# Macaron layer on 8 cores: warm-up products on a constant, the output projection in plain fp32, and one load moved

## The edit

- The warm-up products take the launch's constant 1.0 with stride 0 for both operands, in plain fp32 and with 128 columns. They wait for nothing, and the wait for the identity moves to the first `turn_x`. Their number goes from 9 and 4 to 10 and 2.
- `out_proj` is two plain fp32 products (one for each half of the tokens) of `ya_dims` and `wa_raw`. `ya_hi` and `ya_lo` give way to one copy `keep_ya` on ScalarE, and the output projection's columns of the attention weights are no longer split.
- The load of sequence 1 goes into the queue one expert later (n == 2).
- The cost table of `plan()` and the places in `TURN` are new, so steps move within the orders of all four engines. At the start, for example, ScalarE's `x_hi` of the first sequence goes ahead of the second weight piece, and TensorE's `up_proj` goes ahead of `logits`.

```diff
-WARM_UP = (9, 4)
-WARM_MATMUL = (0.42, 0.215)
+WARM_UP = (10, 2)
+WARM_MATMUL = (0.43, 0.3)
...
-    "logits": "4 30 183 220",
+    "logits": "5 32 185 213",
...
-    "split_first_hi": "1 2",
-    "split_first_lo": "3 4",
-    "split_gate_hi": "3",
+    "split_first_hi": "1 4",
+    "split_first_lo": "3 5",
+    "split_gate_hi": "2",
...
-    "x_hi": "4 20 28 51 112 130",
-    "x_lo": "5 47 67 128 205 251",
+    "x_hi": "3 23 26 51 112 129",
+    "x_lo": "4 50 62 127 204 247",
...
             for n in range(1, NE):
                 sp.dma_start(w_raw[:, ORDER[n], 0:2], experts[ORDER[n]][:, 0:2]).then_inc(w_loaded[n + 1], 16)
                 load_down(n - 1)
-                if n == 1:
+                if n == 2:
                     load_x(1)
...
-                s.copy(wa_hi[:], wa_raw[:]).then_inc(wa_hi_done, 1)
+                s.copy(wa_hi[:], wa_raw[:, 0:QKV]).then_inc(wa_hi_done, 1)
...
-            def ya_high(b):
+            def keep_ya(b):
                 act.wait_ge(yaT_done, b + 1)
-                s.copy(ya_hi[:], ps_of("turn_ya", b)[:, 0:SEQ]).then_inc(yahi_done, 1)
+                if b:
+                    act.wait_ge(wo_done, b)
+                read_bank(s.copy(ya_dims[:], ps_of("turn_ya", b)[:, 0:SEQ]), "turn_ya", b)
...
-            def ya_low(b):
-                dve.wait_ge(yahi_done, b + 1)
-                read_bank(v.tensor_tensor(ya_lo[:], ps_of("turn_ya", b)[:, 0:SEQ], ya_hi[:].bitcast(F32), ALU.subtract), "turn_ya", b)
-
...
-            pe.wait_ge(ident_made, 1)
 
             def warm_up(k):
 
 
+                ones = nc.const_aps.tensor(1.0, (P, P), F32)
                 for _ in range(WARM_UP[k]):
-                    t_.matmul(work_ps[-1][:].rearrange("p (n c) -> p n c", n=4), ident_r[:],
-                              ident_r[:].rearrange("p (n c) -> p n c", n=1).broadcast_to((P, 4, P)), start=True, stop=True)
+                    t_.matmul(work_ps[-1][:, 0:P], ones, ones, start=True, stop=True)
...
             def turn_x(l):
+                if l == 0:
+                    pe.wait_ge(ident_made, 1)
                 bank_free(pe, "turn_x", l)
...
             def out_proj(b):
-                pe.wait_ge(yahi_done, b + 1)
+                pe.wait_ge(att_loaded, 16)
+                bank_used(pe, "turn_ya", b)
                 bank_free(pe, "out_proj", b)
-                tile = [(ps_of("out_proj", b)[:, j * P:(j + 1) * P], slice(j * P, (j + 1) * P)) for j in range(SUB)]
-                for j, (o, q) in enumerate(tile):
-                    t_.matmul(o, ya_hi[:, q], wa_hi[:, QKV:], start=j == 0, stop=False)
-                    t_.matmul(o, ya_hi[:, q], wa_lo[:, QKV:], start=False, stop=False)
-                bank_used(pe, "turn_ya", b)
-                for j, (o, q) in enumerate(tile):
-                    ins = t_.matmul(o, ya_lo[:, q], wa_hi[:, QKV:], start=False, stop=j == SUB - 1)
+                for j in range(SUB):
+                    ins = t_.matmul(ps_of("out_proj", b)[:, j * P:(j + 1) * P], ya_dims[:, j * P:(j + 1) * P], wa_raw[:, QKV:],
+                                    start=True, stop=True)
                 ins.then_inc(wo_done, 1)
```

More of the change, by code:

```diff
@@ L186 @@
                "up_proj": ".705", "down_proj": ".896", "last_down": ".448", "project": ".67", "turn_k": ".18", "turn_q": ".35",
-               "turn_m": ".24", "scores": ".232", "mix": ".238", "turn_v": ".36", "values": "1.48", "more_values": "1.48", "turn_o": ".4",
-               "turn_ya": ".2", "out_proj": ".66"},
-    "scalar": {"load_table": ".2", "split_hi": ".51", "split_first_hi": ".31", "split_gate_hi": ".1", "split_att_hi": ".38",
+               "turn_m": ".24", "scores": ".232", "mix": ".238", "turn_v": ".36", "values": "1.43", "more_values": "1.43", "turn_o": ".4",
+               "turn_ya": ".2", "out_proj": ".448"},
+    "scalar": {"load_table": ".2", "split_hi": ".51", "split_first_hi": ".31", "split_gate_hi": ".1", "split_att_hi": ".26",
                "x_hi": ".26", "gate_tanh": ".12", "silu": ".49", "keep_qkv": ".33 .36 .12", "place_v": ".9", "place_k": ".36 .37 .37 .37",
[2 rows of a table removed]
[2 rows of a table added]
                "moments": ".095 .066 .18", "normed": ".26p .258p", "x_lo": ".334", "join_two": ".101", "gate_max": ".1r", "less_max": ".09r",
@@ L209 @@
 SELF = 0.11
-HANDOVER = {("ya_lo", "out_proj"): -0.14, ("x_lo", "project"): -0.14, ("x_lo", "logits"): 0.08, ("x_lo", "gate_proj"): -0.17, ("stats", "moments"): 0.02, ("normed", "turn_x"): 0.19, ("compare", "lower"): 0.2, ("weights", "collect"): 0.2, ("collect", "collect"): 0.0, ("score_max", "row_max"): 0.2,
+HANDOVER = {("x_lo", "project"): -0.14, ("x_lo", "logits"): 0.08, ("x_lo", "gate_proj"): -0.17, ("stats", "moments"): 0.02, ("normed", "turn_x"): 0.19, ("compare", "lower"): 0.2, ("weights", "collect"): 0.2, ("collect", "collect"): 0.0, ("score_max", "row_max"): 0.2,
             ("newton", "scale_heads"): 0.18}
 TABLE_LOAD = 1.3
-LOADED = {"x": (3.1, 8.8), "small": 5.4, "expert": (5.0, 5.8, 7.1, 9.9, 11.4, 12.6, 14.0, 15.3, 16.7, 17.8), "att": 19.0}
+MODE_CHANGE = 0.1
+LOADED = {"x": (3.1, 10.3), "small": 5.4, "expert": (5.0, 5.8, 7.1, 9.3, 11.4, 12.6, 14.0, 15.3, 16.7, 17.8), "att": 19.0}
 def plan():
@@ L235, in plan @@
     step(G, "make_ident", at=0.6)
-    step(T, "warm_up", 0, after=[("make_ident",)])
+    step(T, "warm_up", 0, at=0.85)
     step(G, "make_ranks", after=[("make_ident",)])
@@ L341, in attention @@
         step(T, "turn_ya", b, after=[("combine", b)])
-        step(S, "ya_hi", b, after=[("turn_ya", b), last("out_proj", b - 1)])
-        step(V, "ya_lo", b, after=[("ya_hi", b)], frees_bank=("turn_ya", b))
-        step(T, "out_proj", b, after=[("ya_hi", b), ("ya_lo", b)])
+        step(S, "keep_ya", b, after=[("turn_ya", b), last("out_proj", b - 1)], frees_bank=("turn_ya", b))
+        step(T, "out_proj", b, after=[("keep_ya", b)])
         step(V, "add_att", b, after=[("out_proj", b)], frees_bank=("out_proj", b))
@@ L416, in plan @@
     order = {T: [], V: [], S: [], G: []}
-    table = None
+    table, by_columns = None, False
     unmet = {k: len(needs[k]) + (follows[k] is not None) for k in needs}
@@ L447, in plan @@
             table = new_table(k) or table
+            if e == T and (k[0] in ("values", "more_values")) != by_columns:
+                t += MODE_CHANGE
+                by_columns = not by_columns
         lasts, port = doing[e][1].pop(0)
@@ L514, in macaron @@
         wa_raw = sb("wa_raw", [P, QKV + DIM])
-        wa_hi, wa_lo = sb("wa_hi", [P, QKV + DIM], F32R), sb("wa_lo", [P, QKV + DIM], F32R)
+        wa_hi, wa_lo = sb("wa_hi", [P, QKV], F32R), sb("wa_lo", [P, QKV], F32R)
         ident_r = sb("ident_r", [P, P], F32R)
@@ L556, in macaron @@
         rden = sb("rden", [P, 16, HPS])
-        ya_hi, ya_lo = sb("ya_hi", [P, SEQ], F32R), sb("ya_lo", [P, SEQ], F32R)
+        ya_dims = sb("ya_dims", [P, SEQ])
         x_loaded, small_loaded, att_loaded, x_stored = ([sem(f"x_loaded{b}") for b in range(BATCH)], sem("small_loaded"),
@@ L582, in macaron @@
         values_done, v_gated = sem("values_done"), sem("v_gated")
-        ya_done, yaT_done, yahi_done, wo_done = sem("ya_done"), sem("yaT_done"), sem("yahi_done"), sem("wo_done")
+        ya_done, yaT_done, wo_done = sem("ya_done"), sem("yaT_done"), sem("wo_done")
         dve_self, pool_self = sem("dve_self"), sem("pool_self")
@@ L898, in _ @@
                     "gate_tanh": gate_tanh, "silu": silu, "keep_qkv": keep_qkv, "place_v": place_v, "place_k": place_k, "unmask_k": unmask_k, "place_q": place_q, "place_m": place_m,
-                    "exp": exp, "keep_o": keep_o, "ya_hi": ya_high}
+                    "exp": exp, "keep_o": keep_o, "keep_ya": keep_ya}
             for step, args in PLAN["scalar"]:
@@ L942, in split_att_lo @@
                 dve.wait_ge(wa_hi_done, 1)
-                v.tensor_tensor(wa_lo[:], wa_raw[:], wa_hi[:].bitcast(F32), ALU.subtract).then_inc(wa_lo_done, 1)
+                v.tensor_tensor(wa_lo[:], wa_raw[:, 0:QKV], wa_hi[:].bitcast(F32), ALU.subtract).then_inc(wa_lo_done, 1)
             def stats(l):
@@ L1269, in _ @@
                     "denominators": denominators, "normalise": normalise, "times_lambda": times_lambda, "combine": combine,
-                    "ya_lo": ya_low, "add_att": add_att}
+                    "add_att": add_att}
             for step, args in PLAN["vector"]:
```

## The program it belongs to

```python
x = x + 0.5 * moe(layernorm(x))        # E = 8, top 2, hidden 256, silu(x @ w_gate[e]) * (x @ w_up[e]) @ w_down[e]
x = x + attention(layernorm(x))        # 16 query heads, 4 key heads of 8; rotary; two softmaxes per head,
                                       # y = [a1 - lp*a2, a1 + lp*a2];  return y @ Wo.T
x = x + 0.5 * moe(layernorm(x))
```

## The kernel as it stood

| | before |
|---|---|
| median time of the slowest core | 144.91 us |
| the profiled execution: its own time / the span in its profile | 144.77 / 143.1 us |
| spans of the 8 cores | 142.2 to 143.1 us |
| granted TensorE clock, lowest and highest core | 0.999, 1.0 |
| TensorE busy (matmul / weight load) | 137.2 us (96%) / 122.5 us (86%) |
| VectorE, ScalarE, GpSimd busy | 118.1 us (83%), 80.6 us (56%), 23.8 us (17%) |
| down projection, L1352, 284 matmul records | 35.8 us busy |
| warm-up, L1283, 13 matmul records | 5.4 us busy |
| TensorE idle until GpSimd made the identity (L665) | 1.6 us |
| low part of the attention output, L1252, 2 subtractions | 0.8 us busy |

### One profiled run, no edit

One profiled execution on the slowest core, in us unless ns is written; L12 is line 12 of the kernel. 1 busy time (PEld: TensorE's weight loads), 2 busy tenths in 40 slices (PEclk: granted clock), 3 DMA queues, 4 the chain that ended last, 5 costly groups with the idle time before them and its releaser, 6 DMA issues.

```text
span 143.1 us, 3261 instructions; the slowest of 8 cores (142.2 to 143.1 us)
## 1 busy us (share of the span) xinstructions
PE 137.2 (96%) x1145; PEld 122.5 (86%) x1145; DVE 118.1 (83%) x387; ACT 80.6 (56%) x160; POOL 23.8 (17%) x87
## 2 busy tenths in 40 slices
PE   5999999999999999879999999999999999999993
PEld 4689999998999999666569687666999999999992
DVE  0588899999999999999999997533988989569493
ACT  4247645123987734899999897994323145330310
POOL 3100189934400400140004000100000100000000
DMA  4799810000000000000000000000000000001001
GB/s 65 157 284 302 280 40 0 2 5 0 0 0 7 0 2 0 5 0 0 0 0 5 2 0 0 5 0 0 5 0 0 2 0 5 2 0 41 0 0 37
DMA packets 4144, 4.48 MB, mean 31 GB/s; under 512 B 544, under 2 KB 3104, under 8 KB 4128
## 3 DMA queue, kind: packets, MB, share of 16 engines
q1 hardware_dynamic: 4128, 4.27, 10.9%
HBM read 4.01 MB, written 0.26 MB: 30 GB/s over the span
## 4 chain that ended last, share of the span: by engine, by line
PE 68%; DVE 17%; DMA 5%; issue 4%; SPq 2%; ACT 2%; POOL 1%; DVEq 0%
PE bank L1352 16%; PE bank L1465 6%; DMA w_raw<-in_experts_dram 5%; PE bank L1324 4%; PE bank L1287 4%; PE bank L1289 4%; PE bank L1325 4%; PE bank L1288 4%; PE bank L1329 4%; DVE mx L1195 3%; PE bank L1448 3%; DVE x_sb L1093 3%; PE bank L1452 3%; PE bank L1468 2%; PE bank L1449 2%
## 5 line engine op out<-in xcount | busy, mean ns | idle before, releaser
L1352 PE MATMUL bank<-w_raw,hid 128*128 128x128 f32 x284 | 35.8, 276 | 0.0
L1352 PEld LDWEIGHTS bank<-w_raw,hid 128*128 128x128 f32 x284 | 33.7, 192 | 0.0
L1070 DVE TENSOR_TENSOR hid<-act_g,bank 128x512 f32<-128x512 f32 x36 | 24.2, 683 | 7.1 <-PE bank L1289 6.9
L827 ACT ACTIVATE act_g<-bank 128x512 f32<-128x512 f32 x27 | 16.1, 610 | 18.2 <-PE bank L1329 17.8
L1195 DVE TENSOR_REDUCE mx<-bank 128x4 f32<-128x512 f32 (+1 forms) x40 | 25.4, 683 | 0.5 <-PE bank L1435 0.2
L880 ACT ACTIVATE probs<-bank 128x512 f32<-128x512 f32 x48 | 25.0, 599 | 0.3 <-PE bank L1452 0.2
L1287 PE MATMUL bank<-x_hi,w_hi 128*128 128x256 f32 x72 | 21.1, 293 | 0.0
L1289 PE MATMUL bank<-x_lo,w_hi 128*128 128x256 f32 x72 | 20.2, 280 | 0.0
L1288 PE MATMUL bank<-x_hi,w_lo 128*128 128x256 f32 x72 | 20.2, 280 | 0.0
L1324 PE MATMUL bank<-x_hi,w_hi 128*128 128x256 f32 x72 | 19.7, 296 | 0.3 <-ACT x_hi L813 0.2
L1325 PE MATMUL bank<-x_hi,w_lo 128*128 128x256 f32 x72 | 18.5, 280 | 0.0
(11 more groups left out here) (165 smaller groups left out, 248.7 us busy)
## 6 DMA issues: line engine op xcount, KB each, us to landing
w_raw<-in_experts_dram SPq DMA_DIRECT2D x8, 256.0 KB, 7.2
w_raw<-in_experts_dram SPq DMA_DIRECT2D x11, 128.0 KB, 6.9
x_sb<-in_x_dram SPq DMA_DIRECT2D x2, 128.0 KB, 4.2
wa_raw<-in_att_w_dram SPq DMA_DIRECT2D x1, 176.0 KB, 8.4
out_dram<-x_sb SPq DMA_DIRECT2D x1, 128.0 KB, 2.1
out_dram<-x_sb SPq DMA_DIRECT2D x2, 64.0 KB, 1.6
small<-in_small_dram SPq DMA_DIRECT2D x1, 28.0 KB, 4.0
```

Source lines behind the costliest of these rows:

```text
L827: read_bank(s.activation(act_g[:, c % 3, :], ps_of("gate_proj", c)[:], ACT.Silu), "gate_proj", c)
L1070: read_bank(v.tensor_tensor(hid[:, c % 4, :], act_g[:, c % 3, :], ps_of("up_proj", c)[:], ALU.mult), "up_proj", c)
L1352: ins = t_.matmul(down_of(c, j), hid[:, c % 4, tokens], w_raw[:, e, 2, h * P:(h + 1) * P], start=h == 0, stop=h == 1)
```

## Measured

New time over old: 0.987, so faster.

| | before | after |
|---|---|---|
| median time of the slowest core | 144.96 us (6 runs, 144.66 to 145.14) | 143.12 us (7 runs, 142.76 to 143.22) |
| ratio after / before, 95% interval | | 0.987 (0.9855 to 0.9885) |
| span in the profile, slowest core | 143.1 us | 141.4 us |
| spans of the 8 cores | 142.2 to 143.1 us | 140.2 to 141.4 us |
| granted TensorE clock, lowest and highest core | 0.999, 1.0 | 1.0, 1.0 |

The kernel is 1.84 us faster, 1.3%. That is a small change, but far outside the scatter of the runs.

What follows compares the result with a forecast made beforehand. TensorE was taken to bound the kernel, busy for most of the span. Gains of 0.4 us (start) and 0.42 us (output projection) made 0.8 us, 144.9 to 144.1 us, with 8 chances in 10 for 143.2 to 144.9 us.

Steps and rivals of the forecast that it cites:

- the term for the output projection: TensorE's output projection: two plain fp32 products, 0.45 us, replace six fp32r products, 0.66 us; 0.42 us less in all.
- the term for the start: First real product on TensorE: x_hi cast before the second weight piece, gate_proj perhaps 0.6 us earlier, 0.4 us counted.
- The step that failed: New order of steps elsewhere than the places priced: may cost or give some tenths, counted as nothing.
- given back at up_proj: Start of TensorE's work: up_proj then needs the second weight piece, so 0.4 us is counted of perhaps 0.6 us.
- The wait near 12 us: TensorE's gap at 12.05 us: loading sequence 1 later brings the weight piece forward 0.43 us, so the start's gain stays.
- Two VectorE subtractions less: VectorE loses two subtractions with the new output projection; little of that is on the path, counted as nothing.
- The rival: Warm-up with 2 products after the transposes leaves TensorE's clock low: about 2 us lost, 146.1 us; no separate chance given.

## Afterwards

### Why the prediction was wrong

The direction was right, and so was the term for the output projection; the term for the start was near in size, by luck. The sum was 0.8 us where 1.84 us was measured, and 143.12 us fell just below the range.

**The cause of the outcome.** Of the 1.84 us, about 0.8 us comes from two neighbouring steps of GpSimd. In the kernel before, two casts that fill the unused columns of the query tiles ran right behind the GpSimd power of the third layernorm, at 32.34 us. At 32.42 us VectorE started the two xn instructions (the normalisation) which that power had released. They took 1.38 us beside the casts and take 0.60 us without them. TensorE stood at the transposes that need xn, and VectorE, along which the chain of waits ran for the next 25 us, was 0.8 us late. The new order makes the same casts 7.4 us earlier, at 24.9 us. With only these two steps exchanged, the kernel before had a ratio of 0.9947 to itself unchanged (0.77 us less, 0.46 to 1.09; medians 144.03 and 144.98 us). With the casts put back behind the power, the ratio of the whole change rose from 0.9855 to 0.9931 (1.1 us). In every trace, on all eight cores, the two xn took about 1.38 us where the casts started just ahead of them and 0.60 us where they did not.

That the casts hold xn back is shown; by which part of the chip is not. The Trainium skill, SBUF — State Buffer, "Who interferes with whom", gives a rule for it: VectorE's two-port modes and GpSimd want one pair of ports, and "Whoever issues first gets the shared pair for the whole instruction; the other fully blocks (not throttle)." The trace agrees with that rule: the first cast had issued 0.08 us ahead, the first xn stood for 0.71 us until this cast, 0.83 us long, ended, and the second xn ended 0.08 us after the second cast. Whether xn ran in a two-port mode no run here shows.

**The step that failed** is the sentence that nothing was counted "for the new order elsewhere, which may cost or give some tenths": a term was put at nothing, though the order of all four engines had changed. The trace of the kernel before had a gap at exactly such a place. Near 33 us TensorE's second transpose waited 0.17 us for xn, the two transposes took 0.70 us of TensorE instead of 0.26 us, and the chain of waits had 0.71 us of VectorE standing with no releaser ahead of the second xn. What GpSimd did in those 0.7 us, set beside the new places of these steps, would have given 0.44 us at once. That VectorE's delay was worth nearly as much again further on is seen in the chain of waits, which ran along VectorE from there to 58 us; its price came only from the run with the two steps exchanged.

**The start: counted 0.4 us, near in size and by luck.** The prediction had the first product 0.6 us earlier and 0.2 us of it given back at up_proj (the second product of an expert), which needs the second weight piece. With only the start changed (the warm-up, the first product's operand cast first, the load of sequence 1 later) the kernel was 0.38 us faster (0.21 to 0.54); in the two traces of the whole change and of the kernel before, at full clock, 0.22 us of it is left. But the first product came 1.1 us earlier in the median of the cores. And it was not up_proj that gave it back: on the slowest core TensorE had to wait 1.05 us for the low part of the next expert's weights, which used to be there in time. Two misses cancelled. The wait near 12 us that the later load was to remove is gone, but there was little to remove: it was a wait of the weight load (0.29 us), and the matmuls themselves stood for only 0.1 us, on three of the eight cores.

**The output projection: counted 0.42 us, measured 0.48 us (0.34 to 0.63).** With it alone the kernel took 0.9967 of the time. Four plain fp32 records took 0.44 us where six fp32r products took 0.62 to 0.66 us. Two VectorE subtractions less (0.8 us) gave nothing beyond it that the interval shows, as predicted.

**A smaller term that was missed: about 0.35 us.** In the last stage of attention two groups of value products, of 32 columns, now stand side by side on TensorE. Parting them again cost 0.34 us in the trace, all of it at the edges of the groups; no difference in time is clear enough to show it. The Trainium skill, TensorEngine Tiling (Array Packing), "Key Properties", says that a change of tiling mode drains TensorE; the trace agrees, with 0.09 us ahead of such a group, 0.13 us between its last product and the next kind, and a slower first product behind it (0.22 instead of 0.12 us to its successor).

**The rival did not come.** The prediction feared that TensorE would be at its low clock when the real products began; no row gave the length or the price of that. With 2 warm-up products instead of 4 behind the transposes, the second gate product followed the first by 0.34 us (0.22 us before), and all later ones by 0.12 us, as before. The warm-up itself was never on the path, so making it wait for nothing gave nothing that a run here shows.

The sum by the traces, at the same amount of TensorE work and in medians over the cores: 0.22 (start) + 0.82 (casts moved, by the spans) + 0.36 (value groups) + 0.44 (projection) = 1.84 us, and some 0.1 us is given back in the last stage, which makes the 1.7 us by which the spans differ. That the first sum is also the measured 1.84 us is chance. The whole change without the casts' new place agrees: 0.22 + 0.36 + 0.44 = 1.02 us, and 1.0 us was measured. Nothing clear of the noise is left for the rest of the new order.

### What to carry to other kernels

When a change reorders engines, price the gaps of the kernel before one by one: for each, find what the late engine did, what its neighbours did in that moment, and where these steps stand in the new order. Here an instruction that took over twice its usual time, with "issue" and no releaser in the chain, was held up by another engine: what GpSimd runs beside a VectorE instruction is the first thing to check. Time won at the start is kept only if the next loads are there too, and here small groups of narrow products were cheaper side by side.

### What the runs showed of the hardware that was not expected

- Two GpSimd casts of 0.83 and 0.62 us, started 0.08 us ahead of VectorE's two xn instructions, lengthened these from 0.60 to 1.38 us; with the casts anywhere else they took 0.60 us in every run, on all eight cores.
- The change between products of 128 columns and of 32 columns and back costs TensorE about 0.2 us of gaps and, with the slower first product and the group's own longer end, 0.34 us for one more parting.
- The same kernel before took 144.96 us, 146.54 us and 162.06 us on the chips of this study, at granted clocks of 1.0, 0.98 and 0.83. In a profile at 0.83 the granted clock is 1.00 for the first 10 us and 0.81 from 20 us on. The Trainium skill, TensorE: Matmul & The Clock Gate, "Seeing it yourself", tells of a limiter that takes a whole die to 13/16 of the clock when several of its cores run dense matmuls. The level of 0.81 agrees with it; the whole die does not: in many executions two neighbouring cores ran at 0.83 and the other two of their die at 1.0 (161.79 us: cores 0 and 1 at 0.83, 2 and 3 at 1.0), although all eight ran the same program.
- At that clock the exchange of the casts, worth 0.77 us at full clock, was worth nothing (1.0003), while in the same executions the cores at a clock of 1.0 finished 1.0 us earlier with it. What an experiment on waits says holds for the clock at which it ran.
